# Cosine stage of half a batch moved onto TensorE in 32-sample blocks, with the two tails merged

**Profiler page.** The page is one execution under the profiler, slowest core; times in us unless marked ns, Lnnn a source line. Parts: engine busy times, 40 slices in busy tenths (PEclk is TensorE's granted clock), DMA queues, the critical chain, the costliest instruction groups (busy, mean ns, idle before and its releaser), DMA issues. The chain is left out here.

```text
span 3371.9 us, 37419 instructions
## 1 busy us (share of the span) xinstructions
PE 2869.3 (85%) x12376; PEld 2345.9 (70%) x12376; DVE 1537.9 (46%) x1726; ACT 973.2 (29%) x1561; POOL 1439.2 (43%) x1253
## 2 busy tenths in 40 slices
PE   8989989989989989999989998876666989746356
PEld 7878877878877768787868787665544777635244
DVE  0130111130120663421663423897886867686953
ACT  3253203253202234202234301312222444232332
POOL 7545326545434023463022462166662444474430
PEclk9999999999999999999999999997878999878678
DMA  8768648867747767756766756656448555342211
GB/s 268 238 197 243 199 157 259 244 198 244 219 154 226 229 188 218 221 170 229 231 209 192 234 175 199 196 164 212 139 156 277 165 189 196 120 135 93 78 60 50
DMA packets 454548, 638.11 MB, mean 189 GB/s; under 512 B 38513, under 2 KB 189041, under 8 KB 453874
## 3 DMA queue, kind: packets, MB, share of 16 engines
q1 hardware_dynamic: 345984, 436.31, 42.2%
q10 hardware_dynamic: 107378, 199.67, 18.3%
q0 software_dynamic: 1024, 0.07, 0.1%
HBM read 459.21 MB, written 176.69 MB: 189 GB/s over the span
## 5 line engine op out<-in xcount | busy, mean ns | idle before, releaser
L816 ACT ACTIVATE w_hi<-raw 128x512 fp32r<-128x512 f32 x792 | 492.4, 629 | 1562.4 <-PE ps L1190 1177.5
L1188 PE MATMUL ps<-w_hi,a_hi 128*128 128x512 f32 x1568 | 625.3, 399 | 110.7 <-ACT w_hi L816 43.2
L1188 PE MATMUL ps<-a_hi,w_hi 128*128 128x512 f32 x1456 | 587.2, 403 | 110.9 <-DVE a_lo L1794 32.2
L1189 PE MATMUL ps<-w_lo,a_hi 128*128 128x512 f32 x1568 | 619.9, 395 | 0.0
L1190 PE MATMUL ps<-w_hi,a_lo 128*128 128x512 f32 x1568 | 618.7, 395 | 0.0
L652 POOL TENSOR_TENSOR pv<-sm,vv 128x512 f32<-128x512 f32 x200 | 273.4, 1367 | 778.9 <-DMA vv<-qkv_scratch 765.2
L1189 PE MATMUL ps<-a_lo,w_hi 128*128 128x512 f32 x1456 | 577.5, 397 | 0.0
L1190 PE MATMUL ps<-a_hi,w_lo 128*128 128x512 f32 x1456 | 577.1, 396 | 0.0
L611 POOL TENSOR_TENSOR w_lo<-raw,w_hi 128x512 fp32r<-128x512 f32 x312 | 407.6, 1309 | 346.1 <-ACT w_hi L816 344.4
L1188 PEld LDWEIGHTS ps<-w_hi,a_hi 128*128 128x128 f32 x1568 | 300.3, 191 | 189.0 <-issue 44.9
L1188 PEld LDWEIGHTS ps<-a_hi,w_hi 128*128 128x128 f32 x1456 | 280.2, 192 | 175.2 <-issue 48.9
(11 more groups left out here) (128 smaller groups left out, 3114.5 us busy)
## 6 DMA issues: line engine op xcount, KB each, us to landing
raw<-enc_w SPq DMA_DIRECT2D x560, 256.0 KB, 3.5
enc_lo_scratch<-w_lo SPq DMA_DIRECT2D x280, 256.0 KB, 3.7
w_lo<-enc_lo_scratch ACTq DMA_DIRECT2D x280, 256.0 KB, 3.0
qkv_scratch<-stage ACTq DMA_DIRECT2D x192, 256.0 KB, 2.3
w_lo<-late_lo_scratch ACTq DMA_DIRECT2D x192, 256.0 KB, 3.0
qk<-qkv_scratch SPq DMA_DIRECT2D x128, 256.0 KB, 5.7
raw<-xs SPq DMA_DIRECT2D x96, 256.0 KB, 3.8
late_lo_scratch<-pre_lo SPq DMA_DIRECT2D x72, 256.0 KB, 3.5
```

Of the source, the lines that this page charges most:

```text
L816: act.activation(dst, raw[:, j, 0:width], ACT.Identity).then_inc(hi_done, 1)
L1188: pe.matmul(out, lh, rh, start=start, stop=False)
L1189: pe.matmul(out, lh, rl, start=False, stop=False)
```

**Old kernel.**

- time, median of 3 runs: 3375.34 us (3369.37 to 3381.05)
- the profiled execution's own time: 3374.01 us
- its span: 3371.9 us
- PE busy: 2869.3 us (85%)
- DVE busy: 1537.9 us (46%)
- POOL busy: 1439.2 us (43%)
- ACT busy: 973.2 us (29%)
- mean granted TensorE clock: 0.926

**Reference program.**

```python
Ri, Ii = (R[:, :, None, :], I[:, :, None, :])
Rj, Ij = (R[:, None, :, :], I[:, None, :, :])
phase = jnp.arctan2(Ii * Rj - Ri * Ij, Ri * Rj + Ii * Ij)
f = jnp.cos(phase) * strength[..., None]          # strength: (B, 4, 4)
sup_r = jnp.einsum('bijd,bjd->bd', f, R)
sup_i = jnp.einsum('bijd,bjd->bd', f, I)
norm = jnp.sqrt(jnp.sum(sup_r ** 2 + sup_i ** 2, axis=-1, keepdims=True) + 1e-08)
sup_r = sup_r / norm
sup_i = sup_i / norm
mr = sup_r @ meas_Mr.T - sup_i @ meas_Mi.T
mi = sup_r @ meas_Mi.T + sup_i @ meas_Mr.T
amp = jnp.sqrt(mr ** 2 + mi ** 2)
out = jax.nn.gelu(_ln(amp @ post_W.T + post_b, post_g, post_be), approximate=False)
...
h = jnp.concatenate([z, r_x], axis=1)             # z is out, r_x is (1024, 2048)
h = jnp.maximum(h @ W_top1 + b_top1, 0.0)
h = jnp.maximum(h @ W_top2 + b_top2, 0.0)
y = h @ W_top3
```

**Modification.** The second half's cosine stage is done by blocks of 32 samples x 4 states on the 128 partitions, both components of 512 columns each; 16 blocks in all. For each block ScalarE and VectorE scale R and I to unit length (`block_units`). TensorE multiplies them by a 128x128 matrix of the samples' strengths (`block_sums`), VectorE multiplies the result by the units, TensorE adds both components with the identity and a term for zero states (`block_gains`), VectorE weights R and I by it, and TensorE sums over the states and turns the result in one set of eight matmuls with 32 columns (`block_turn`). These matmuls are plain fp32. The norm of the sums is taken from their squares, and the strengths go through DRAM once to reach the block layout.

The first six steps of `dense(1)` run before the blocks and the other ten between them. Both tails run after the blocks, interleaved, and share the post and top weights. In the encoders some early chunks are rounded one or two loop passes sooner (`early_high`).

```diff
+BLOCK = P // N
+BLOCKS = HALF // BLOCK
+ZBUF = 5
+AHEAD_DENSE = 6
+TAIL_QUADS = 7
...
+            def block_load(g):
+                bt, at = g // N, g % N * BLOCK
+                if g >= ZBUF:
+                    sp.wait_ge(q_done, g - ZBUF + 1)
+                for n in range(N):
+                    sp.dma_start(zt[n * BLOCK:(n + 1) * BLOCK, g % ZBUF, :, :],
+                                 ri[1, n, :, bt, at:at + BLOCK, :].rearrange("c b d -> b c d"))\
+                        .then_inc(z_loaded[g % ZBUF], 16)
...
             store_ri(1, N - 1)
             for c in range(2):
                 sp.wait_ge(ri_stored[c], 2 * 16 * N + 16)
-            unit_load(1, 0, 0, UNITS)
+            sp.wait_ge(sup_step, 12 + 6 * UNITS)
+            for g in range(3):
+                block_load(g)
             dense_quads(1, 1, 2)
-            unit_load(1, 0, 1, UNITS + 1)
-            dense_quads(1, 2, 6)
-            unit_load(1, 1, 0, UNITS + 2)
-            dense_quads(1, 6, 8)
-            for u, qs in ((3, (0,)), (4, (1, 2)), (5, (3,)), (6, (4,)), (7, ())):
-                unit_load(1, u // 2, u % 2, UNITS + u)
-                for q in qs:
-                    tail_quad(0, q)
-            for q in range(5):
-                tail_quad(1, q)
+            block_load(3)
+            block_load(4)
+            at = 2
+            for g in range(ZBUF, BLOCKS):
+                to = min((AHEAD_DENSE + g) // 2, KX // 2)
+                dense_quads(1, at, max(at, to))
+                at = max(at, to)
+                block_load(g)
+            for q in range(TAIL_QUADS):
+                tail_quad(q)
...
+            def block_sum(g):
+                pool.wait_ge(z_squared, g + 1)
+                if g >= 2:
+                    pool.wait_ge(u_done, g - 1)
+                pool.tensor_tensor(aa[:, g % 2, :], zsq[:, g % 2, 0, :], zsq[:, g % 2, 1, :], ALU.add)\
+                    .then_inc(z_summed, 1)
+            def block_strength(g):
+                if g >= 3:
+                    pool.wait_ge(g_done, g - 2)
+                pool.tensor_tensor(sblock[:, g % 3, :].rearrange("p (j b) -> p j b", b=BLOCK),
+                                   sT[:, g, :, None].broadcast_to([P, N, BLOCK]),
+                                   fold[:, 0:1, :].broadcast_to([P, N, BLOCK]), ALU.mult).then_inc(blocks_built, 1)
+            def block_zeros(g):
+                pool.wait_ge(z_summed, g + 1)
+                pool.tensor_scalar(zm[:, g % 3, :], aa[:, g % 2, :], 0.0, 4.0, ALU.is_equal, ALU.mult)\
+                    .then_inc(zeros_found, 1)
+            def norm_sums(j):
+                pool.wait_ge(norm_in, j + 1)
+                pool.tensor_tensor(nsq[:, 0:4, :], nsq[:, 0:4, :], nsq[:, 4:8, :], ALU.add).then_inc(norm_step, 1)
+                pool.wait_ge(norm_step, 3 * j + 1)
+                pool.tensor_tensor(nsq[:, 0:2, :], nsq[:, 0:2, :], nsq[:, 2:4, :], ALU.add).then_inc(norm_step, 1)
+                pool.wait_ge(norm_step, 3 * j + 2)
+                pool.tensor_tensor(nsum[:, 2 * BLOCK * j:2 * BLOCK * (j + 1)], nsq[:, 0, :], nsq[:, 1, :], ALU.add)\
+                    .then_inc(norm_step, 1)
+            pool.wait_ge(folds, 2)
+            pool.wait_ge(strength_loaded, 16 * N)
+            def dense_low(k):
+                j = (2 * k + 1) % RING
+                low(dense + 2 * k + 1, j, w_hi[:, j, :], w_lo[:, j, :])
+            for k in range(4):
+                dense_low(k)
+            block_sum(0)
+            at = 4
+            for g in range(BLOCKS):
+                block_strength(g)
+                block_zeros(g)
+                if g + 1 < BLOCKS:
+                    block_sum(g + 1)
+                to = min(KX, AHEAD_DENSE - 1 + g if g < 1 else AHEAD_DENSE + g)
+                for k in range(at, to):
+                    dense_low(k)
+                at = to
+                if g >= 5 and g % 2:
+                    norm_sums((g - 5) // 2)
+            assert at == KX
+            for j in range((BLOCKS - 5) // 2 + 1, BLOCKS // 2):
+                norm_sums(j)
...
                             i0 = t * EARLY_STEP + EARLY_QUADS + EARLY_UNITS * w
-                            for i in range(i0 + n, i0 + (EARLY_UNITS if n == N - 1 else n + 1)):
-                                early_high(i)
+                            for i in range(2 * n, min(2 * n + 2, EARLY_UNITS)):
...
+            act.wait_ge(gathered, 16 * N * BATCH // P)
+            act.dma_start(turned_strength.rearrange("t p i j -> p t (i j)"),
+                          strength[:, BT:2 * BT, :, :].rearrange("p t i j -> p t (i j)")).then_inc(strength_stored, 16)
...
+            def block_squares(g):
+                act.wait_ge(z_loaded[g % ZBUF], 64 * (g // ZBUF) + 64)
+                if g >= 2:
+                    act.wait_ge(z_summed, g - 1)
+                act.activation(zsq[:, g % 2], zt[:, g % ZBUF], ACT.Square).then_inc(z_squared, 1)
+            def block_roots(g):
+                act.wait_ge(z_summed, g + 1)
+                if g >= 2:
+                    act.wait_ge(u_done, g - 1)
+                act.activation(y0[:, g % 2, :], aa[:, g % 2, :], ACT.Abs_reciprocal_sqrt, bias=epsc[:, 2:3])\
+                    .then_inc(z_seeded, 1)
+                act.wait_ge(z_seeded, g + 1)
+                act.activation(yz[:, g % 2, :], y0[:, g % 2, :], ACT.Square).then_inc(z_rooted, 1)
+            def pair_high(j):
+                turned_sup = bank(0, 3).rearrange("p (x b) -> p x b", b=2 * BLOCK)
+                act.wait_ge(st_done, 2 * j + 2)
+                act.activation(a_hi[:, 8:16, 2 * BLOCK * j:2 * BLOCK * (j + 1)], turned_sup, ACT.Copy).then_inc(st_high, 1)
+                if j:
+                    act.wait_ge(norm_step, 3 * j)
+                act.activation(nsq[:, :, :], turned_sup, ACT.Square).then_inc(norm_in, 1)
+            dense_high(0)
+            dense_high(1)
             transposes()
-            dense_highs(1, 1, 3)
-            norm_squares()
-            magnitudes(UNITS + 1, 1)
-            dense_highs(1, 3, 6)
-            magnitudes(UNITS + 2, 0)
-            dense_highs(1, 6, 8)
-            norm_root()
-            magnitudes(UNITS + 3, 1)
+            norm_squares(0, 4)
+            dense_high(2)
+            block_squares(0)
+            dense_high(3)
+            norm_squares(4, 8)
+            block_roots(0)
+            block_squares(1)
+            dense_high(4)
+            block_squares(2)
+            block_roots(1)
+            dense_high(5)
+            dense_high(6)
+            for i in range(BLOCKS + 2):
+                if i + 3 < BLOCKS:
+                    block_squares(i + 3)
+                if i + 2 < BLOCKS:
+                    block_roots(i + 2)
+                if AHEAD_DENSE + i + 1 < KX:
+                    dense_high(AHEAD_DENSE + i + 1)
+                if i >= 3 and i % 2:
+                    pair_high((i - 3) // 2)
...
             tail_highs(0)
+            measure(0)
+            amplitude(0)
+            act.wait_ge(sup_sum, 1)
+            act.activation(nrm[:, 2:4, :], nrm[:, 2:4, :], ACT.Sqrt, bias=epsc[:, 1:2]).then_inc(sup_root, 1)
+            measure(1)
+            amplitude(1)
+            deviation(0)
+            prepare(ACT.Gelu, 2 * STEPS)
+            tail_highs(5)
+            post_gelu(0)
+            deviation(1)
+            post_gelu(1)
+            tail_highs(6, 256)
+            top(0)
+            top(1)
...
+            def block_sums(g):
+                pe.wait_ge(blocks_built, g + 1)
+                pe.wait_ge(u_done, g + 1)
+                if g:
+                    pe.wait_ge(p_done, g)
+                for c in range(2):
+                    last = pe.matmul(bank(0, c), sblock[:, g % 3, :], uz[:, g % 2, c, :], start=True, stop=True)
+                last.then_inc(v_done, 1)
+            def block_gains(g):
+                pe.wait_ge(p_done, g + 1)
+                pe.wait_ge(zeros_found, g + 1)
+                if g:
+                    pe.wait_ge(q_done, g)
+                for c in range(2):
+                    pe.matmul(bank(0, 2), ident[:, :], pp[:, g % 2, c, :], start=(c == 0), stop=False)
+                pe.matmul(bank(0, 2), sblock[:, g % 3, :], zm[:, g % 3, :], start=False, stop=True).then_inc(g_done, 1)
+            def block_turn(g):
+                pe.wait_ge(q_done, g + 1)
+                if g >= 2 and g % 2 == 0:
+                    pe.wait_ge(st_free, g // 2)
+                    pe.wait_ge(norm_in, g // 2)
+                for x in range(8):
+                    at = 2 * BLOCK * x + BLOCK * (g % 2)
+                    last = pe.matmul(bank(0, 3)[:, at:at + BLOCK], qq[:, g % 2, x // KD, P * (x % KD):P * (x % KD + 1)],
+                                     fold[:, 1, :], start=True, stop=True)
+                last.then_inc(st_done, 1)
+            def cosines(e0, e1):
+                banks(1, e1 + 4)
+                for k in range(AHEAD_DENSE):
+                    dense_step(1, k)
                 banks(0, e0 + 4)
```

(278 more changed lines are left out.)

237 lines of the change are left out of this document (109 added, 128 removed).

**Effect.** Run time went down by 2.6%.

The kernel took 3288.77 us, median of four runs (3287.02 to 3293.41), beside 3378.2 us of the kernel before in the same runs: ratio 0.9742, 95% interval 0.9724 to 0.976. That is 89 us less. The profiled execution has a span of 3285.2 us, 86.7 us less than before.

A forecast was written before the change was run, and what follows sets the result against it. VectorE and GpSimd were taken to pace the second half's units, with a tail alone after. Streams' end 2905, start 37 to 2942, blocks 155 to 3097, merged tails to 3272, plus 13: 3285 us, range 3235 to 3345.

The forecast's parts named there:

- the whole gain, 90 us: Second half's units and tails, behind the streams' end: all 90 us saved lie on the path that sets the end.
- from there to the first block: Streams' end at 2905 us to 2942 us: transposes, first block's units and six dense steps, 37 us.
- the blocks: Second half's cosine stage: ten periods at 9.5 us and eight at 7.5 us, 155 us, ending at 3097 us.
- the tails to the end, with 13 us of allowance: Merged tails: about 145 us of TensorE plus 30 us of waits; 13 us for start-up losses, partly lower clock and output.
- 6.3 us estimated: TensorE's work in a block without a dense step: 4.3 us for five fp32 matmuls, 2 us for eight turning ones.
- the 5.5 to 8 us reckoned: VectorE per block, some 4096 elements a partition: 8 us at its mean beside GpSimd, 5.5 us at clean two-input speed.
- The price of 512 fp32 columns, 0.85 us: Blocks' fp32 matmuls on TensorE: priced from four fp32 transposes of 128 columns every 0.85 us, giving 4.3 us for five.
- The strongest way to the other side: Blocks: VectorE-TensorE waits keep the clock low; periods of 18 and 13 us, 284 us, end near 3410 us; slower 0.05.

**Why the time came out near 3285 us, and what in the prediction was wrong.**

The predicted time, 3285 us, was 4 us off, but by errors that cancel, and that is luck. The prediction expected the whole gain, 90 us, behind the end of the streams. That part gave 59 us, and 28 us came from the encoders, which the sum left out. In the span after the change the terms compare so:

| | predicted us | measured us |
|---|---|---|
| up to the end of the streams | 2905 | 2879.6 |
| from there to the first block | 37 | 48.7 |
| the blocks | 155 | 188.5 |
| the tails to the end, with 13 us of allowance | 188 | 168.3 |
| end | 3285 | 3285.2 |

The stage and the tails so took 25.5 us more than reckoned. The other 5 us between 90 and 59 us lie in the kernel before, for which the prediction took 2905 and 3375 us where its span has 2907.2 and 3371.9 us.

**The main cause.** The sums over the states left VectorE and GpSimd, which had paced the second half's units, for TensorE, and the two tails run interleaved. That gave two thirds of the gain. With the early calls of the encoders put back to their old places, the kernel still took 59.7 us less than before (3313.0 against 3372.7 us). Before, VectorE worked 257 us of the 339 us of the second half's units, with TensorE busy 155 us at a clock of 0.72, and a tail of 126 us followed alone. After, the blocks take VectorE 98 us and TensorE does the sums in plain fp32. From the end of the streams to the end of the last block it is 237 us instead of the 339 us of the units. What follows is 168 us instead of 126 us, since it now holds both tails. One third is something else: two lines in the encoders, which call `early_high` sooner. Alone in the kernel before, they gave 30.6 us (3342.1 against 3372.7 us), and the two parts add up to the whole within 1 us. In single traces the time up to the end of the streams differs by up to 7 us between kernels with the same order of these calls, and by 28 us in the mean between the two orders.

**The step that failed.** The prediction put the whole gain of 90 us behind the streams. The description of the change names the early high parts' new order, and the sum gave it no price. It lay on TensorE's path all the same. In its order GpSimd made the low part of the next weights only behind two early chunks' low parts, and waited 18 us for the high parts of these. TensorE stood four times, twice in each of the first two encoder steps (5.0 us three times, 3.7 us once). It started again at the lower clock, with matmuls 0.43 us apart instead of 0.23 us. The first stop of 5.0 us cost 7.5 us by the evictions around it, 7.2 us by the count of matmuls, and the stretches with the four stops hold 128 matmuls fewer: 28.8 us. A difference of the order in which one engine does small work must be priced by who waits behind it, not by its own busy time.

**The blocks were mis-sized: 155 us predicted, 188.5 us measured** (2928.4 to 3116.9 us). The single costs came out right. Two fp32 matmuls of 512 columns take 1.72 us, the eight turning ones 1.70 us, three more 2.66 us: 6.1 us, against 6.3 us estimated. The last blocks come every 6.1 and 6.7 us. VectorE needs 6.0 us a block, within the 5.5 to 8 us reckoned.

One of these costs was right by luck. The price of 512 fp32 columns, 0.85 us, was taken from four transposes of 128 columns. Those ran at a granted clock of 0.50. At 1.00 nearly twice as many start in a microsecond (12 instead of 7), while an fp32 matmul of 512 columns needs 0.86 us at 1.00. A transpose stands as one record and such a matmul as two, so the two aren't priced alike. The transposes before, and those after behind a shorter wait:

```profile
3252.00:3253.00 1.00, 1.00 (x7) 1.00 (x6) 0.76 (x2) 0.64 (x2) 0.00 (x0) 0.50 0.00 0
```

```profile
2894.00:2895.00 1.00, 1.00 (x12) 1.00 (x11) 1.00 (x2) 0.94 (x3) 0.00 (x0) 1.00 0.02 8
```

What was left out of the blocks is a loop through GpSimd. It waits until the gains of an earlier block are done, then makes the strength matrix (0.40 us), the zero mask (1.92 us), the sum of squares (1.26 us), and only then the low part (1.71 us) for the dense step at which TensorE stands by then. TensorE waits 3.5 to 3.9 us in each of eight such blocks. In the one shown, the dense step behind the wait takes 4.3 us instead of 2.7 us, since half of it runs at the lower clock. That period takes 14.4 us (14.8 us in the mean of seven) instead of 9.5 us. With the low part made first, and nothing else changed, a block took 10.5 us, and TensorE's waits for the low part fell from 31.3 to 8.7 us. The clock between 2950 and 3000 us rose from 0.84 to 1.00. The kernel took 3248.7 us, 34.7 us less than the change as made when both are held against the kernel before beside them. All blocks together then take 152 us, near the 155 us predicted.

**The strongest way to the other side** was a low clock in the blocks with periods of 18 and 13 us and an end near 3410 us. The mechanism was right in kind: the clock was 0.87 in the blocks with dense steps between them, and each of the eight waits of 3.5 to 3.9 us had matmuls at the lower clock behind it. It was too dark in size, since in most blocks the fp32 matmuls behind the dense step already ran at the higher clock again (0.86 us for 512 columns).

The Trainium skill, page "TensorE: Matmul & The Clock Gate", section "HAM oscillation — how this bites in real kernels", describes a loop in which the wait of each iteration lets the clock fall again each time. The trace agrees: behind a 3.9 us wait six or more of the dense step's twelve matmuls stand 0.43 us apart (1.2 GHz). In the run with the low part made first no such wait is longer than 2.4 us. Behind the first four of its five they stand 0.23 us apart (2.4 GHz), and only behind the last, of 2.3 us, do eight stand 0.43 us apart.

**The start-up was short by 12 us.** 37 us were reckoned from the streams' last R eviction to the first block; it was 48.7 us (2879.6 to 2928.4 us). TensorE still worked on the I product for 8 us after that eviction, and later waited for low parts three times (8.7 us together). The longest of these waits, 5.1 us, goes back to SyncE's order, by the trace. SyncE issued twelve loads of the new blocks, 5.5 us, ahead of the weights' loads, and ScalarE stood 5.9 us for the weights:

```profile
2894.57 5.52 SPq L511 DMA_DIRECT2D zt<-ri_scratch  x12
2900.19 0.37 SPq L315 DMA_DIRECT2D raw<-top  x1
...
2905.34 0.63 ACT L883 ACTIVATE w_hi<-raw 128x512 fp32r<-128x512 f32 x1 [5.94 <-DMA raw<-top]
```

No run has these loads in another order, so what they cost the whole is not shown.

**The tails were nearly right, and the allowance was too large.** 175 us were predicted for the tails with their waits, and 13 us more allowed for start-up, clock and output; from the last block to the end of the span it took 168 us. These 20 us too many hid part of what the blocks and the start-up lacked. TensorE was busy 154 of 166 us at a clock of 0.98, where the single tail had 90 of 126 us at 0.86. Twice the single tail would be 252 us, less the transposes at its start. That the rest comes from the interleaving is read from the traces; a kernel with the blocks and the tails one after the other was not run, so the 59.7 us aren't split between the two.

**What to carry to other kernels.**

Compare the order of work on every engine between two kernels before pricing the large part of a change: two moved lines in a stage that nobody meant to speed up were worth 30 us of 89 us. In a loop over several engines, find for each in-order engine the wait that it stands in and what lies behind it; work that another engine needs soonest goes ahead of work that waits for that engine's results. Price a stall of TensorE with the slow matmuls that follow it, here 7.5 us for a wait of 5.0 us. And before a cost is taken from rows of another operation, read the granted clock of these rows.

**What the hardware showed that was not expected.**

GpSimd's zero mask, one input and two operations on 512 elements, takes 1.92 us, more than its addition of two tiles of the same size (1.26 us when undisturbed). A plain fp32 matmul appears in the trace as two matmul and two weight-load records; 512 columns take 0.86 us, 3.8 times the 0.225 us of an fp32r one. The Trainium skill, page "FP8 and Floating Point Precision", section "TensorE Precision Notes", says that true fp32 makes four passes through the array; the trace agrees with the time, while its records show two.
